# A deformable convolution with routed experts: the image two ahead is loaded over four strips, not in the last one

## The edit

In the two steps that sample images 0 and 1, the load of strip s-1 of the image two ahead is issued in strip s, for s = 1 to 4, in the second slot; strip 4 issues the last load too, two slots later. The statistics of a strip of pixels are taken in the strip that loads them, so 8, 8, 8 and 16 of the 40, in the same range of slots. The loads of images 0 and 1, ahead of these steps, stay as they are.

```diff
@@ SyncE, strip_body
-                elif last and step.sample is not None and step.refill is not None:
-                    sp.wait_ge(staged, STAGE * STRIPS * (step.table + 1))
-                    for i in range(STRIPS):
-                        sp.wait_ge(conv_done, START + PAIRS * (STRIPS * step.sample + s) + LOAD_SLOTS * i + 1)
+                elif s > 0 and step.sample is not None and step.refill is not None:
+                    sp.wait_ge(staged, STAGE * (STRIPS * step.table + s + 1))
+                    for i in range(s - 1, STRIPS if last else s):
+                        slot = LOAD_SLOTS * (i - s + 1)
+                        sp.wait_ge(conv_done, START + PAIRS * (STRIPS * step.sample + s) + slot + 1)
                         load_x(step.refill, i)
@@ VectorE, strip_body
+                        if step.refill is not None and s > 0 and STAT_FROM <= l < STAT_TO:
+                            a_strip, slots = HALVES * STRIP_PIX // STAT_PIX, STAT_TO - STAT_FROM
+                            done = 0 if step.only_refill else a_strip * (s - 1)
+                            pieces = HALVES * STAT_PIECES - done if last else a_strip
+                            for n in range((l - STAT_FROM) * pieces // slots, (l - STAT_FROM + 1) * pieces // slots):
+                                x_stat(step.refill, done + n)
                         if last and step.refill is not None:
-                            if STAT_FROM <= l < STAT_TO:
-                                pieces, slots = HALVES * STAT_PIECES, STAT_TO - STAT_FROM
-                                for n in range((l - STAT_FROM) * pieces // slots, (l - STAT_FROM + 1) * pieces // slots):
-                                    x_stat(step.refill, n)
```

## What the kernel has to compute

```python
x = x + deform_conv(gn(x), offset_conv(gn(x)))   # 3x3: 9 taps, 4 corners each, bilinear
x = x + moe(gn(x))                               # 4 experts, top-1, and a shared one
# gn: mean and variance of each group of 8 channels over the whole image
```

## Baseline

| | before |
|---|---|
| median of 3 runs (lowest to highest) | 3345.52 us (3341.24 to 3349.19) |
| the profiled execution: its time, its span | 3344.91 us, 3343.1 us |
| mean granted TensorE clock | 0.988 |
| busy: PE, DVE, ACT, POOL | 95%, 82%, 50%, 54% |
| DMA | 1087.36 MB, 325 GB/s on average |

### Its profile

How to read it: one execution, slowest core, us unless ns; L and a number is a source line. 1 busy time by engine, 2 the same in 40 slices (tenths; PEclk the granted TensorE clock), 3 DMA queues, 4 the chain that set the end, 5 groups by cost and what they waited for, 6 DMA issues and landing times. The chain is left out here.

```text
span 3343.1 us, 57618 instructions
## 1 busy us (share of the span) xinstructions
PE 3176.0 (95%) x19520; PEld 2636.9 (79%) x19520; DVE 2729.6 (82%) x6951; ACT 1681.8 (50%) x3250; POOL 1807.7 (54%) x2312
## 2 busy tenths in 40 slices
PE   6798998988999999999999999999999999999999
PEld 4576776766788888878788888888878888888888
DVE  3588988879788888879888788888889989999543
ACT  3466666545455555454545455555445555555211
POOL 0366676656555555555556555555556666666100
PEclk9899999999999999999999999999999999999999
DMA  9899999999899999999999999989999999999201
GB/s 335 296 358 377 385 381 371 396 384 367 291 329 344 341 337 349 321 365 337 319 312 361 317 352 319 352 316 347 327 333 358 353 368 346 368 360 352 104 32 48
DMA packets 338739, 1087.36 MB, mean 325 GB/s; under 512 B 36816, under 2 KB 91632, under 8 KB 338192
## 3 DMA queue, kind: packets, MB, share of 16 engines
q0 software_dynamic: 259200, 943.83, 77.2%
q1 hardware_dynamic: 78160, 134.61, 11.1%
q10 hardware_dynamic: 1088, 5.24, 0.4%
HBM read 1000.23 MB, written 83.33 MB: 324 GB/s over the span
## 5 line engine op out<-in xcount | busy, mean ns | idle before, releaser
L482 POOL DMA_INDIRECT corners<-table,entry x1800 | 1695.2, 942 | 1214.2 <-PE p_turn L685 701.0
L941 DVE SCALAR_TENSOR_TENSOR p_blend<-corners,weight,p_blend 128x256 f32<-128x256 f32 x3600 | 1492.3, 482 | 365.9 <-ACT p_blend L511 360.4
L701 PE MATMUL p_acc<-val,wdef 128*128 128x256 f32 x7200 | 1718.8, 382 | 0.0
L701 PEld LDWEIGHTS p_acc<-val,wdef 128*128 128x128 f32 x7200 | 1307.6, 192 | 142.8
L520 ACT ACTIVATE val<-p_turn 128x512 f32<-128x512 f32 x900 | 536.0, 596 | 1217.8 <-PE p_turn L685 1171.3
L511 ACT ACTIVATE p_blend<-corners,small,weight 128x256 f32<-128x256 f32 x1800 | 956.9, 563 | 174.6 <-DMA corners<-table,entry 138.7
L941 DVE SCALAR_TENSOR_TENSOR corners<-corners,weight,p_blend 128x256 f32<-128x256 f32 x1800 | 778.6, 473 | 0.0
L685 PE MATMUL p_turn<-idn,corners 128*128 128x128 f32 x3600 | 575.8, 280 | 121.6 <-DVE corners L941 114.0
L685 PEld LDWEIGHTS p_turn<-idn,corners 128*128 128x128 f32 x3600 | 425.2, 144 | 271.8 <-issue 192.5
L818 PE MATMUL p_moe<-xm,wexp 128*128 128x256 f32 x1800 | 467.7, 383 | 0.0
L818 PEld LDWEIGHTS p_moe<-xm,wexp 128*128 128x128 f32 x1800 | 333.8, 190 | 53.9 <-issue 12.8
(11 more groups left out here) (106 smaller groups left out, 1393.0 us busy)
## 6 DMA issues: line engine op xcount, KB each, us to landing
table<-turned SPq DMA_DIRECT2D x180, 224.0 KB
corners<-table,entry POOLq DMA_INDIRECT x1800, 6.2
xin<-x_in_dram SPq DMA_DIRECT2D x20, 1280.0 KB, 11.1
out_dram<-x SPq DMA_DIRECT2D x20, 1280.0 KB
x<-x_in_dram SPq DMA_DIRECT2D x16, 1280.0 KB, 9.7
table<-corners SPq DMA_DIRECT2D x60, 224.0 KB, 3.6
x<-x_in_dram ACTq DMA_DIRECT2D x4, 1280.0 KB, 22.0
wdef<-w_deform_dram SPq DMA_DIRECT2D x1, 2304.0 KB, 13.0
```

The source lines that it names most:

```text
L482: nc.gpsimd.indirect_dma_start(corners[:, local % RING, :], None, tables[step.sample][:, :], bass.IndirectOffsetOnAxis(ap=entry[j][:, t, k ...
L701: mm = nc.tensor.matmul(p_acc[g % 2][:, PIX * m:PIX * (m + 1)], wdef[:, HALVES * k + h, P * m:P * (m + 1)], val[:, l % 2, h, :], start=(k ...
L941: nc.vector.scalar_tensor_tensor(out=corners[:, unit, 0:CH] if c == 3 else acc, in0=corners[:, unit, CH * c:CH * (c + 1)], scalar=weight[j ...
```

## Timing with the edit

The kernel needs nearly the same time, 0.31% less.

| | before | after |
|---|---|---|
| median (lowest to highest), us | 3345.58 (3341.24 to 3349.19), 8 runs | 3336.03 (3328.14 to 3338.61), 8 runs |
| ratio to before, 95% interval | | 0.9969 (0.9958 to 0.998) |
| the profiled execution: time, span, us | 3344.91, 3343.1 | 3335.11, 3333.3 |
| mean granted TensorE clock | 0.988 | 0.989 |

The kernel is 9.6 us, 0.3%, faster. These are the windows of the trace after that answer to the earlier trace rows, with the same columns.

The account below looks back on a forecast made before the run. TensorE sets the time in the image 1 step except in its last strip's burst; the image 0 step is held by bytes. 3345.5 - 7 (image 1 step) - 3 (image 0 step) = 3335.5 us, range 3325 to 3348.

Parts of the forecast that it names:

- The gathers fall behind in the burst: Image 1 step, last strip: five 1.3 MB loads saturate DMA, gathers fall behind; 12.5 us of full-clock work lost.
- The statistics have room on VectorE: The eight statistics a strip gains take 3.8 us of VectorE, which at 61.50 us of 75 has room.
- The step that samples image 0 is held by bytes: Image 0 step: burst loses 9.6 us more than ordinary windows; DMA shares 1.00 and 0.99, so only 3 us gained.
- Each of three strips of the step that samples image 1 loses 1 us: Image 1 step: 1 us lost in each of three strips, 2.5 in the last; 5.5 given back, 7 us gained.
- The strongest way to slower: No gather slack behind store and residual load: eight changed strips stall about 4 us each, about 3355 us; slower 0.08.

## Looking back

### Why the sum came out right and its terms did not

The main cause: in the step that samples image 0, the burst of five 1.3 MB loads starved the gathers; spread over four strips it does so far less. Over the 50 us of that burst a gather landed 12.2 us after its issue before and 8.5 after. With the loads and their statistics spread in that step alone the kernel took 3335.45 us against 3344.23 before, the whole gain; with them spread in the next step alone it took 3344.1 us, no gain at all.

- **The gathers fall behind in the burst: right.** In the burst of the step that samples image 1, from 1470 to 1520 us, SyncE's transfers took 47.1% of the DMA engines' time and a gather landed 15.0 us after its issue; after the change it was 26.8% and 8.2 us. From 678 to 728 us, in the burst of the step that samples image 0, ScalarE's blends waited 15.9 us for gathers and TensorE was busy for 37.41 of 50 us; after the change it was 8.9 and 43.82.
- **The statistics have room on VectorE: not contradicted, but their share stays open.** With the loads alone spread, and all 40 statistics in the last strip, the kernel took 3338.28 us, 6.0 less than before; its interval overlaps that of the change. By the lengths of the strips the loads alone give 9.6 of the first step's 11.0 us.
- **The step that samples image 0 is held by bytes, a byte moved out of its last strip costs nearly its time in another, and 3 us are gained there: the first failed step.** It gave 9 to 11 us in four traces. Three loads are 3.9 MB, 9.6 us at the 410 GB/s that the engines reached in the burst. They lengthened strips 1 to 3 by 1.1 us in the trace after, and by -0.6 to +3.4 us in the four traces with these loads spread, while the last strip became 9 to 13 us shorter. The DMA share of 1.00 was read as a full pipe, but it stood beside 384 and 379 GB/s, and the burst's 1.02 beside 410: there was room for 7 to 8% more. The loss was mis-sized as well: the prediction took 9.6 us from a window that opened at 700 us, but the burst began at 679, not at about 690; by marks in the program, the last table store that each strip issues, the last strip was 151.2 us long and the strip before it 133.2, 18.0 us less.
- **Each of three strips of the step that samples image 1 loses 1 us, and 7 us are gained there: the second failed step.** Strips 1 to 3 lost 3.7, 3.6 and 3.2 us. TensorE had been busy all the time there behind a store and a residual load of 1.3 MB, and the prediction took that for room for a third transfer in the same row; there was little: from 1300 to 1440 us the blends waited 7.3 us for gathers, where it had been 2.3. With the load in slot 12 of 45, some 30 us behind the residual load and not half a microsecond, the three strips lost 1.6 us together, and that wait was 3.1 us. The last strip, which issues two loads, gained 7.7 us, where the prediction had 10 (12.5 lost, 2.5 left).
- **The strongest way to slower, no slack behind the store and the residual load and about 4 us lost in each changed strip: nearly true for three of the eight strips.** It didn't decide, because the strips of the first step have no store and, but for the last, no residual load beside theirs, and the last strips regained more.

So 3335.5 us was met by luck, by two errors that cancel: 3 us forecast and 11 measured in one step, 7 forecast and about -3 measured in the other (in the run that changed that step alone, 0.1 us by the medians). What stays open: whether the late load is faster in timed runs (3328.8 us, 3326 to 3340), and what the two loads in the last strip still cost; a later place for those wasn't tried.

### What to carry to other kernels

When bulk loads share the DMA engines with gathers that run a fixed ring ahead, one load at a time can be nearly free where five are not; but where it is put in the loop counts as much as the number. Look up what is already in flight at that point: a stretch in which the compute engine is just full may have little slack left. And size a stall by marks in the program, a store that every strip issues, rather than by windows cut at a fixed time, which may miss its beginning.

### What the runs showed of the hardware

A DMA share of about 1.00 didn't mean that nothing more fits: in the step that samples image 0 it stood beside 379 and 384 GB/s in ordinary windows and beside 410 in the burst, and the 3.9 MB moved there lengthened three strips by 1.1 us in the trace after and by -0.6 to 3.4 us in four traces, where 9.6 us would be their time at 410 GB/s. Nor did a share of 1.03 mean that compute waits: with the load late in the strip, TensorE stayed at 10.00 of 10 us at 414 GB/s; with the load right behind the residual it had 8.33 of 10 at 409. The gathers' time to landing differed between the two over the 40 us from the residual load's issue, with 3.54 MB in SyncE's queue in both: 8.8 and 9.6 us.
